# Attention and experts on one core: the block's finish behind the first gating, Wo products over three rounds, routing steps reordered

**Trace summary.** How to read it: one execution, slowest core, us unless ns; L and a number is a source line. 1 busy time by engine, 2 the same in 40 slices (tenths; PEclk the granted TensorE clock), 3 DMA queues, 4 the chain that set the end, 5 groups by cost and what they waited for, 6 DMA issues and landing times.

```text
span 770.8 us, 15214 instructions
## 1 busy us (share of the span) xinstructions
PE 636.3 (83%) x5866; PEld 252.6 (33%) x5866; DVE 431.0 (56%) x1126; ACT 569.5 (74%) x661; POOL 161.8 (21%) x149
## 2 busy tenths in 40 slices
PE   4478999999899999998599999987799999327850
PEld 2232211113213444432034444421234444116740
DVE  6997277702624555546525455376245464685963
ACT  2479899997998888879598888797688888003520
POOL 1122000000041122230412112314011211342432
PEclk9778999999999999999799999998899999757985
DMA  9500002600054444120624443103434530137931
GB/s 331 191 28 29 35 5 95 246 22 8 1 159 137 134 139 151 42 59 1 191 76 143 130 135 94 52 12 110 120 113 132 152 120 20 39 107 248 294 116 37
DMA packets 47639, 82.02 MB, mean 106 GB/s; under 512 B 5456, under 2 KB 25168, under 8 KB 47568
## 3 DMA queue, kind: packets, MB, share of 16 engines
q1 hardware_dynamic: 45088, 76.31, 30.4%
q0 software_dynamic: 2048, 4.20, 1.8%
q10 hardware_dynamic: 432, 0.54, 0.3%
HBM read 64.58 MB, written 16.45 MB: 105 GB/s over the span
## 4 chain that ended last, share of the span: by engine, by line
PE 57%; ACT 18%; DVE 12%; issue 4%; DMA 3%; POOL 2%; SPq 1%; POOLq 0%; DVEq 0%
PE AV L783 25%; ACT res L658 15%; PE S L769 11%; PE UO L857 9%; PE GB L857 5%; DMA gu_ring<-gu_dram 2%; DVE work L1245 2%; PE UO L806 1%; DVE work L1378 1%; ACT work L632 1%; POOL xs_dram L551 1%; POOL y_tok L564 1%; DVE coll L1139 1%; PE GB L793 1%; DVE pwork L1083 1%
## 5 line engine op out<-in xcount | busy, mean ns | idle before, releaser
L658 ACT ACTIVATE res<-S 128x1024 f32<-128x1024 f32 x478 | 463.7, 1045 | 74.3 <-PE S L769 72.1
L783 PE MATMUL AV<-res,vg 128*8 128x512 f32 x2048 | 300.4, 612 | 15.9 <-DVE coll L1139 15.9
L769 PE MATMUL S<-qT,kT 32*128 32x512 f16 x956 | 144.3, 393 | 19.6 <-ACT res L658 14.9
L579 POOL TENSOR_TENSOR work<-work 128x512 f32<-128x512 f32 x64 | 82.0, 1282 | 293.0 <-DVE work L1252 292.9
L769 PEld LDWEIGHTS S<-qT,kT 32*128 32x128 f16 x956 | 37.3, 91 | 254.1 <-ACT res L658 201.1
L551 POOL DMA_INDIRECT xs_dram<-xrow,slot x32 | 31.6, 989 | 215.2 <-DVE slot L1232 206.7
L632 ACT ACTIVATE work<-work,scl 128x512 f32<-128x512 f32 x64 | 46.2, 722 | 40.1 <-DVE work L1245 39.9
L1245 DVE TENSOR_SCALAR work<-GB,scl 128x512 f32<-128x512 f32 x56 | 45.3, 809 | 50.1 <-PE GB L857 50.0
L1252 DVE SCALAR_TENSOR_TENSOR work<-work,scl,UO 128x512 f32<-128x512 f32 x56 | 41.7, 744 | 40.7 <-PE UO L857 40.3
L783 PEld LDWEIGHTS AV<-res,vg 128*8 128x8 f32 x2048 | 34.2, 87 | 79.8 <-issue 27.7
L1396 DVE TENSOR_SCALAR gate_q<-GB 128x512 f32<-128x512 f32 x16 | 11.1, 692 | 80.7 <-PE GB L794 80.7
(11 more groups left out here) (210 smaller groups left out, 610.8 us busy)
## 6 DMA issues: line engine op xcount, KB each, us to landing
gu_ring<-gu_dram SPq DMA_DIRECT2D x60, 512.0 KB, 3.6
dn_ring<-dn_dram SPq DMA_DIRECT2D x60, 256.0 KB, 3.4
work<-in_gu SPq DMA_DIRECT2D x8, 512.0 KB, 10.3
gu_dram<-gu_ring SPq DMA_DIRECT2D x8, 512.0 KB, 2.7
ys_dram<-work SPq DMA_DIRECT2D x60, 64.0 KB, 2.6
work<-in_down SPq DMA_DIRECT2D x8, 256.0 KB, 10.8
dn_dram<-dn_ring SPq DMA_DIRECT2D x8, 256.0 KB, 2.9
work<-xs_dram SPq DMA_DIRECT2D x4, 448.0 KB, 4.8
```

The lines of the kernel that those rows point to most:

```text
L579: nc.gpsimd.tensor_tensor(hid[u % 2], prod[u % 2], sg[u % 2], ALU.mult).then_inc(hid_ready, 1)
L658: nc.scalar.activation(res[:, k % 2, 2 * half:2 * half + 2, :].rearrange("p h t -> p (h t)"), score_banks(i, k, half).rearrange("p h t -> ...
L769: mm = nc.tensor.matmul(banks[:, j % 2, :], kT[r, g, s * P:(s + 1) * P], qT[r, g, :], start=True, stop=True)
L783: mm = nc.tensor.matmul(AV[32 * j:32 * j + HD, :], vg[:, s, G * g + j, :], res[:, k % 2, j, :], start=s == 0, stop=s == ST - 1)
```

**Starting point.**

- time, median of 3 (lowest to highest): 769.53 us (768.27 to 771.33)
- the profiled execution: its time, its span: 772.57 us, 770.8 us
- TensorE busy: 636.3 us (83%)
- ScalarE busy: 569.5 us (74%)
- VectorE busy: 431.0 us (56%)
- chain that ended last, by engine: TensorE 57%, ScalarE 18%, VectorE 12%
- TensorE's values products waiting for VectorE's gating, 200 to 620 us: 15.0 us in 5 waits, longest 7.2 us
- TensorE busy, granted clock, 372 to 382 us: 2.15 us, 0.72
- TensorE busy, granted clock, 395 to 460 us: 62.81 us, 1.00

**Reference program.**

```python
q, k = l2norm(heads(x_norm @ Wq)), l2norm(heads(x_norm @ Wk)); v = heads(x @ Wv)
resonance = sigmoid((q @ k.T - THRESH) * SHARP)
collapse = (resonance * (q @ gq)[:, None] * (k @ gk)[None, :]) @ v
x = x + layernorm(collapse @ Wo + bo)                    # each inner layernorm has its own weights
xn = layernorm(x) * ln_gamma + ln_beta
topv, topi = top_k(softmax(xn @ router_w), 2)            # weights made to sum to 1
out = sum(comb[:, e] * swiglu(xn, gate_up_w[e], down_w[e]) for e in range(8)) + swiglu(xn, shared)
x = x + layernorm(out)
```

**Patch.** The finish moves from round 16, where it stands ahead of the first gating, to round 17, behind it. The three Wo products of the first three head groups, all in round 63 before, go to rounds 61, 62 and 63. Turning, routing and ranking come one or two rounds earlier, the expert units two rounds earlier. The steps of `expert_in` are taken apart: the router needs only the first of them; the scaled rows follow the choice, the split of the rows and the shared expert's input follow the places. The tail takes the same new order.

```diff
--- before.py
+++ after.py
@@ -72,9 +72,9 @@
 X_TOP, HID_BITS = 14, 22
 
 
-OUT_ROUND, TURN_ROUND, ROUTE_ROUND, RANK_ROUND, SHARED_ROUND, FINISH_ROUND = 1, 8, 10, 12, 13, 16
-FIRST_UNIT, LAST_UNIT = 22, 59
-PROJECT_ROUND = 63
+OUT_ROUND, TURN_ROUND, ROUTE_ROUND, RANK_ROUND, SHARED_ROUND, FINISH_ROUND = 1, 7, 8, 10, 13, 17
+FIRST_UNIT, LAST_UNIT = 20, 57
+PROJECT_ROUND = LAST_UNIT + LAG + 1
 
 
 MAX_ROUND, BOUND_ROUND, SCALE_ROUND, SPLIT_ROUND = 17, 26, 29, 33
@@ -793,18 +793,18 @@
                 nc.tensor.matmul(GB[:], gm_a[:], qT[:, g, :], start=True, stop=False)
                 nc.tensor.matmul(GB[:], gm_b[:], qT[:, g, :], start=False, stop=True).then_inc(gateb_mm, 1)
 
-            def project_first(i, bank_reader):
-
-                pe.wait_ge(coll_ready, i * NG + NG - 1)
-                pe.wait_ge(*bank_reader)
-                if i == 0:
-                    pe.wait_ge(in_w, 2 * 16)
-
-                    pe.wait_ge(sig_done, 2 * WIDE_TO)
+            def project_first(i, g, bank_reader):
+
+                if g == 0:
+                    pe.wait_ge(*bank_reader)
+                    if i == 0:
+                        pe.wait_ge(in_w, 2 * 16)
+
+                        pe.wait_ge(sig_done, 2 * WIDE_TO)
+                pe.wait_ge(coll_ready, i * NG + g + 1)
                 for j in range(SUB):
-                    for g in range(NG - 1):
-                        nc.tensor.matmul(OB[:, j * D:(j + 1) * D], coll[:, g, j * P:(j + 1) * P], wo_sb[:, g, :],
-                                         start=g == 0 and j == 0, stop=False)
+                    nc.tensor.matmul(OB[:, j * D:(j + 1) * D], coll[:, g, j * P:(j + 1) * P], wo_sb[:, g, :],
+                                     start=g == 0 and j == 0, stop=False)
 
             def project_last(i):
 
@@ -822,7 +822,7 @@
 
             def route(i):
 
-                pe.wait_ge(xn_ready, i * 3)
+                pe.wait_ge(xn_ready, i * 3 - 2)
                 for j in range(SUB):
                     mm = nc.tensor.matmul(OB[:, j * E:(j + 1) * E], xnT[:, j * P:(j + 1) * P], rws[:], start=True, stop=True)
                 mm.then_inc(router_mm, 1)
@@ -949,9 +949,9 @@
                                     reader = gate_up(i, u, part, reader)
                         if LAST_UNIT < k <= LAST_UNIT + LAG:
                             hidden_out(i, NU - LAG + k - LAST_UNIT - 1)
-                    if k == PROJECT_ROUND:
-
-                        project_first(i, (y_ready, i * NU) if experts else (qk_copied, 4 * NB))
+                    if PROJECT_ROUND <= k < PROJECT_ROUND + NG - 1:
+
+                        project_first(i, k - PROJECT_ROUND, (y_ready, i * NU) if experts else (qk_copied, 4 * NB))
                     if k > 0:
                         values(i, k - 1)
                     elif i > 0:
@@ -1173,17 +1173,25 @@
                     else:
                         ins.then_inc(n2_ready, 1)
 
-            def expert_in(i, link):
+            def expert_in(i):
 
                 dve.wait_ge(n2_mm, i)
                 v.tensor_scalar(xnT, UB, scale(S_GAM), scale(S_BET), ALU.mult, ALU.add).then_inc(xn_ready, 1)
+
+            def shared_in(i):
+
                 dve.wait_ge(xn_ready, i * 3 - 2)
                 v.tensor_copy(xn_hi[:], xnT).then_inc(xn_ready, 1)
                 dve.wait_ge(xn_ready, i * 3 - 1)
                 v.tensor_tensor(xn_lo[:], xnT, xn_hi[:], ALU.subtract).then_inc(xn_ready, 1)
+
+            def rows_scaled(i, link):
+
                 rows = [grow[:, n, :].unsqueeze(1).to_broadcast([P, SUB, D]) for n in (0, 1)]
                 link(v.tensor_tensor(xa, tok[:], rows[0], ALU.mult))
                 link(v.tensor_tensor(xa, xa, rows[1], ALU.add))
+
+            def rows_split(i):
 
                 wait(dve, scattered, (i - 1) * 2 * SUB * 16)
                 v.tensor_copy(xrow[:, :, 0:D], xa).then_inc(row_ready, 1)
@@ -1401,11 +1409,14 @@
                         if k == OUT_ROUND:
                             attention_out(i, link)
                         if k == TURN_ROUND:
-                            expert_in(i, link)
+                            expert_in(i)
                         if k == ROUTE_ROUND:
                             choose(i, link)
+                            rows_scaled(i, link)
                         if k == RANK_ROUND:
                             places(i, link)
+                            rows_split(i)
+                            shared_in(i)
                         if k == FINISH_ROUND and i > 1:
                             finish(i - 1, link)
                         for u in range(NU):
@@ -1435,9 +1446,12 @@
                 rounds(i, True)
             collapse(NB - 1, NG - 1)
             attention_out(NB, link)
-            expert_in(NB, link)
+            expert_in(NB)
             choose(NB, link)
+            rows_scaled(NB, link)
             places(NB, link)
+            rows_split(NB)
+            shared_in(NB)
             finish(NB - 1, link)
             for u in range(NU):
                 for part in (0, 2, 1) if u == 0 else (0, 1, 2):
```

**Effect.** Run time went down by 1.8%.

The changed kernel takes 756.09 us (median of 4 runs, 754.22 to 757.83) against 769.33 us before (768.27 to 771.33): a ratio of 0.9824, 95% interval 0.9807 to 0.9841, or about 13.2 us less.

The account below looks back on a forecast made before the run. The prediction took TensorE as the bottleneck where the change acts, ScalarE's sigmoids close behind. From 769.5 us it took 12.3 for the finish and 1 for the Wo spread, added 1 for the tail: 757 us, range 752 to 763.

Parts of the forecast that it names:

- The gross gain, 17.5 us: Second and third expert blocks, gates' copy to first tile turn: the finish costs 8.8 us per block, 17.5 us in two.
- The part that comes back, 5.2 us: First expert tile's copy behind the moved finish: some 2.6 us of stall return per block, 5.2 us in two.
- the tiles in time: Expert tiles: scatter starts about 3 us earlier, tiles are wanted about 4 us earlier, and are expected in time.
- The Wo products over three rounds, with the earlier units, 1 us: Spreading Wo products removes no TensorE work; with two fewer rounds set by ScalarE it gains 1 us.
- The tail, 1 us lost: Tail: the rows' split now stands between slots and scatter, 1.1 us; other moves cancel, 1 us lost.
- the forecast's 12.3 us: Second and third expert blocks: net gain from moving the finish, 17.5 minus 5.2 us.
- The rival: Tiles miss their earlier round, the 8.8 us return whole, earlier routing rounds wait: about 775 us; slower by over 0.5%: 0.03.

**Why the prediction was right, and where its terms were off.**

**The cause.** The main cause is the place of the block's finish in VectorE's list. Before, it stood between the copy of the gates and the first gating of a block, and TensorE's next values products waited 7.2 us for that gating in two blocks. With the finish alone moved behind the gating, and nothing else changed, the kernel took 751.88 us instead of 769.65; with the finish alone put back in the changed kernel it took 765.66 us. The forecast of 757 us (752 to 763) rested on this, and 756.09 us was measured.

**The gross gain, 17.5 us: right.** It was read from two stretches of the trace before: 18.9 us from the gates' copy to the first tile with a finish, 10.1 us without. The finish moved alone brought 17.8 us. That estimate was good since it took the whole stretch, not only the wait of 7.2 us: it also holds the slow products behind the wait. Before the wait eight values products took 1.04 us, after it 1.89 us:

```profile
372.32 1.04 PE L783 MATMUL AV<-res,vg 128*8 128x512 f32 x8
...
381.99 1.89 PE L783 MATMUL AV<-res,vg 128*8 128x512 f32 x8 [7.18 <-DVE coll L1139]
```

That is TensorE at the lower of its two clock levels, 1.2 GHz instead of 2.4 GHz: the profile grants 0.50 of the clock from 382 to 386.3 us, right behind the wait in which TensorE idled, and 1.00 from 395 to 460 us. The Trainium skill (TensorE: Matmul & The Clock Gate, Part 1) says that the array runs at one of two rates and that the lower one is what an idle array falls back to; the trace agrees, 1.89 us against 1.04 us.

**The part that comes back, 5.2 us: right in kind, too small.** The forecast said that the finish would now delay the copy of the first expert tile, since the units had been moved two rounds earlier, and put a bare wait of 2.6 us on each block. In the trace after, the stretch from this gates' copy to the next took 40.9 and 42.4 us in the two blocks with a finish and 38.1 us in the one without: 2.8 us and 4.2 us came back, 7.0 of the 17.4 us that the same comparison gives before. The step that was too small is the price of the wait. Two things show in the block that lost 4.2 us. The wait was 3.13 us, not 2.6, since the finish ran from 522.29 us to 531.37, some 9.1 us instead of the 8.5 us read before: in its new place its first eight operations took 3.89 us instead of 2.32, while one later step took 0.17 us instead of 1.28. And behind the wait eight values products took 1.90 us, the low clock again, which the forecast had counted on the gain's side and left out on this one.

The forecast also expected the tiles in time. The scatter began 26.7 us after the gates' copy ahead of the block where it had begun after 28.6, so 1.9 us earlier and not 3, and in one block the tile landed 1.15 us late. That this cost anything isn't shown: it is the block that lost only 2.8 us, and the first product that reads the tile started 11.4 us after the gates' copy in both, since the copy behind the finish ended last.

That the earlier units brought the time back is shown by a pair of kernels that differ in them alone: with the Wo products in one burst in both, the earlier units took 761.59 us and the old rounds 751.09 us, with 36.4 us for the stretch with and without a finish.

**The Wo products over three rounds, with the earlier units, 1 us: the mechanism taken too lightly.** The forecast argued that the spread removes no work from TensorE. But in a burst of 2.9 us TensorE makes no scores, and ScalarE, which turns the scores of each round into sigmoids, waited 3.1 to 3.4 us for them. Put back into a burst, with all else as changed, the kernel took 761.59 us instead of 756.09; by the trace 3.4 us of that stand in the stretches with the burst. The earlier units alone don't pay: with burst and early units, block 1, which has no finish, takes 38.06 + 39.29 = 77.35 us in the two stretches that they touch (from one gates' copy to the next, up to the second head group's and up to the fourth's), with burst and late units 36.42 + 40.63 = 77.05 us, and only the spread brings it to 38.13 + 38.39 = 76.52 us. Over the four blocks early units and spread together give 0.53 x 3 + 0.7 = 2.3 us where no finish is in their way.

**The routing order: left out of the sum.** It shortens the way into a block's first group by 1.1 us in one block and 0.6 us in two, 2.3 us in all, which no term of the forecast had. In the block with 1.1 us the old order has eight values products at 1.90 us among the routing steps, the low clock, and the new order none. With the tail, which takes the same order, nothing of it is shown in the time: 751.88 us without the new order, 751.09 with it, inside the noise.

**The tail, 1 us lost: right at its start, not shown at its end.** From the last gates' copy to the scatter it took 24.2 us before and 25.6 after, 1.3 us more, and the first tile was turned 1.3 us later (37.8 to 39.1 us). The tail as a whole took 112.2 us before and 111.6 after, and it spreads from 110.4 to 112.4 us over the six profiles; whether the loss reaches the end can't be told from that.

**The sum.** The runs add it up step by step. The finish behind the gating: 769.65 to 751.88 us, 17.8 gained. The new routing order, tail included: to 751.09, 0.8, inside the noise. The earlier units with the spread: to 756.09, 5.0 lost. That leaves 13.6 us, or 13.2 against the 769.33 us timed with the change. So the last step, which the forecast took for part of the gain, lost time, since what it brings (2.3 us) is less than what it takes back from the finish (7.0 us). That the forecast's 12.3 us came so near is in part luck: it underrated what comes back by 1.8 us, and underrated the spread by 1.3 us and left out the routing order on the other side.

**The rival** that the finish would return whole in its new place, 775 us, fell: 7.0 of 17.4 us returned. The tiles did miss their earlier round, by 0.32 us in the block without a finish and 1.15 us in one with it.

**What to carry to other kernels.**

When a long step is moved behind the one that another engine waits for, look at once for the next result that is due from the same engine, and leave the step the time it needs: here 10.6 us from the start of the gating to the first product that reads a tile made the finish's 9 us of VectorE work free (with the finish moved alone), and four rounds' room instead of six cost 7 us in two blocks. Price a wait with the slow products behind it, on the side of the loss as on that of the gain: 7.2 us of wait cost 8.5 to 8.8 us here, and 3.1 us cost 4.2. Don't move the next consumer forward in the same change; the one-line move alone was 4 us faster than the whole. And gathering work into a burst isn't free just because the work stays the same: the engine that is fed from there waits.

**What was not expected of the hardware.**

A VectorE operation can take as long as a GpSimd operation beside it. In the kernel before, a VectorE step on 128x4 elements took 1.28 us, where the steps of that size around it take 0.17 us:

```profile
376.35 1.28 POOL L579 TENSOR_TENSOR work<-work 128x512 f32<-128x512 f32 x1
376.38 1.28 DVE L1028 TENSOR_SCALAR small<-mv 128x4 f32<-128x4 f32 x1
377.70 0.17 DVE L370 TENSOR_SCALAR small<-small 128x4 int32<-128x4 int32 x1
```

It starts 0.03 us after GpSimd's multiply and ends with it, and in the next block the same pair stands so again (537.51 us, 1.28 us beside 1.27). With the finish put back in the changed kernel, where no multiply runs beside it, the same step takes 0.17 us. In the changed kernel the same multiply (370.45 to 371.74 us) falls into the eight weighting operations of the finish, which take 3.89 us instead of 2.32, and in the run with the finish alone moved (376.16 us) they take 3.92 us: the finish pays in either place. All of the extra time stands in one of the eight: it took 1.91 us, from 370.0 to 371.9, where the others took 0.34 to 0.35 us. The Trainium skill (SBUF — State Buffer, section "SBUF: two separate sides") says that GpSimd shares a pair of ports with VectorE instructions that run in a two-port mode or, against a GpSimd operation that reads SBUF, have two inputs there; the one that starts first holds the pair for its whole length and the other blocks. The 128x4 step agrees in time, with 1.28 us for both, though no run here shows in which mode it ran. The weighting operation, which has two such inputs, agrees only in part: by the profile it started 0.4 us ahead of the multiply, and its 1.57 us of extra time are more than the 1.28 us of multiply. What the rest is stays open.
